# Graph network on one core: six of the 416 gathered chunks of the first convolution fetched row by row by SyncE

**Profiler page.** How to read it: one execution, slowest core, us unless ns; L and a number is a source line. 1 busy time by engine, 2 the same in 40 slices (tenths; PEclk the granted TensorE clock), 3 DMA queues, 4 the chain that set the end, 5 groups by cost and what they waited for, 6 DMA issues and landing times. The chain is left out here.

```text
span 2742.4 us, 37671 instructions
## 1 busy us (share of the span) xinstructions
PE 2158.2 (79%) x8811; PEld 1397.4 (51%) x8811; DVE 1917.5 (70%) x6111; ACT 1038.9 (38%) x2316; POOL 1784.7 (65%) x1866
## 2 busy tenths in 40 slices
PE   6999766677666998777977588888887688888886
PEld 3555344444334455333333466666665566666664
DVE  8999678867766437655575567776778577777777
ACT  2777530000002330000000555656662655666653
POOL 1777477777773256777776277777771577777770
PEclk7999868787887999766576777887888778788888
DMA  2323233333333564433333344444441444444441
GB/s 86 93 84 95 92 97 105 106 106 105 105 105 99 172 223 146 124 117 114 105 96 95 119 131 132 139 132 136 134 125 38 147 133 130 139 133 139 133 113 48
DMA packets 161909, 320.25 MB, mean 117 GB/s; under 512 B 35670, under 2 KB 101125, under 8 KB 161740
## 3 DMA queue, kind: packets, MB, share of 16 engines
q0 software_dynamic: 86112, 222.25, 28.8%
q1 hardware_dynamic: 73874, 94.14, 10.3%
q10 hardware_dynamic: 1754, 1.83, 0.2%
HBM read 261.64 MB, written 56.45 MB: 116 GB/s over the span
## 5 line engine op out<-in xcount | busy, mean ns | idle before, releaser
L2040 POOL DMA_INDIRECT p_rows<-node_table,by_dst_take x832 | 790.8, 950 | 379.3 <-issue 246.7
L2255 PE MATMUL p_bank<-p_rows,p_hots 128*128 128x272 f32 x1664 | 602.1, 505 | 71.9 <-DVE p_rows L2080 71.4
L2071 DVE TENSOR_TENSOR acc<-acc,p_bank 128x272 f32 x832 | 358.4, 431 | 254.1 <-issue 123.2
L1877 POOL DMA_INDIRECT a_rows<-feature_table,by_src_take x416 | 402.6, 968 | 158.3 <-issue 125.7
L872 POOL DMA_INDIRECT a_rows<-feature_table,by_src_take x416 | 399.6, 961 | 152.8 <-issue 119.4
L642 DVE TENSOR_TENSOR acc<-acc,a_bank 128x256 f32 x832 | 348.8, 419 | 184.3 <-PE a_bank L1978 124.3
L2255 PEld LDWEIGHTS p_bank<-p_rows,p_hots 128*128 128x128 f32 x1664 | 370.6, 243 | 187.9 <-issue 79.6
L1978 PE MATMUL a_bank<-a_rows,a_hots 128*128 128x256 f32 x832 | 359.1, 551 | 85.9 <-DMA a_rows<-feature_table,by_src_take 36.6
L618 DVE TENSOR_SCALAR a_hots<-col,by_src_local,weight 128x128 f32<-128x128 f32 x848 | 297.4, 352 | 107.3 <-issue 63.1
L904 PE MATMUL a_bank<-a_rows,a_hots 128*128 128x256 f32 x832 | 296.1, 483 | 81.0 <-DMA a_rows<-feature_table,by_src_take 47.6
L1978 PEld LDWEIGHTS a_bank<-a_rows,a_hots 128*128 128x128 f32 x832 | 175.7, 252 | 269.5 <-DVE a_hots L618 177.0
(11 more groups left out here) (456 smaller groups left out, 2944.4 us busy)
## 6 DMA issues: line engine op xcount, KB each, us to landing
p_lists<-local_rows SPq DMA_DIRECT2D x52, 512.0 KB, 4.0
feature_table<-f_y SPq DMA_DIRECT2D x25, 896.0 KB, 4.2
feature_table<-a_y SPq DMA_DIRECT2D x25, 896.0 KB, 4.2
a_rows<-feature_table,by_src_take POOLq DMA_INDIRECT x832, 2.7
p_rows<-node_table,by_dst_take POOLq DMA_INDIRECT x832, 2.8
node_table<-h SPq DMA_DIRECT2D x10, 660.0 KB
x_sb<-in_x SPq DMA_DIRECT2D x12, 256.0 KB
sorted_codes<-code_i,dest POOLq DMA_INDIRECT x187
```

Source lines behind the costliest of these rows:

```text
L1877: pool.indirect_dma_start(rows[:, c % DEEP, :], None, table, bass.IndirectOffsetOnAxis(ap=E.take[:, c:c + 1], axis=0)).then_inc(landed[c % ...
L2040: pool.indirect_dma_start(rows[:, c % SLOTS, 0:HROW], None, node_table, bass.IndirectOffsetOnAxis(ap=E.take[:, c:c + 1], axis=0)).then_inc ...
L2071: v.tensor_tensor(part, part, banks[c % BANKS][:, 0:ACCW], ALU.add).then_inc(added, 1)
L2255: pe.matmul(banks[c % BANKS][:, 0:ACCW], hot[:, c % SLOTS, :], rows[:, c % SLOTS, :], start=True, stop=True).then_inc(summed, 1)
```

**Starting point.**

- time, median of 3 runs: 2742.8 us (2738.77 to 2753.8)
- profiled execution, its own time: 2744.15 us
- profiled execution, span: 2742.4 us
- granted TensorE clock, mean share of full speed: 0.805
- TensorE matmul busy: 2158.2 us (79%)
- VectorE busy: 1917.5 us (70%)
- GpSimd busy: 1784.7 us (65%)
- ScalarE busy: 1038.9 us (38%)
- gathers of the first convolution (L872), first and last start: 327.3 us and 852.4 us

**Computes.**

```python
def graph_conv(x, row, col, etype, W):
    idx = row * N_EDGE_TYPE + etype
    gathered = x[col]
    s = jax.ops.segment_sum(gathered, idx, num_segments=N * N_EDGE_TYPE)
    cnt = jax.ops.segment_sum(jnp.ones((col.shape[0],), x.dtype), idx, num_segments=N * N_EDGE_TYPE)
    col_data = s / jnp.maximum(cnt, 1.0)[:, None]
    return col_data.reshape(N, N_EDGE_TYPE * C) @ W
...
h = silu(dual_gn(x, batch_id, gn1_w, gn1_b))
h = graph_conv(h, row, col, edge_type, conv1_w)
h = silu(dual_gn(h, batch_id, gn2_w, gn2_b))
h = graph_conv(h, row, col, edge_type, conv2_w)
x = layernorm(x + (h + x))
x = layernorm(x + two_attention_layers(x))
```

**Modification.** Six chunks (72, 136, 200, 264, 328 and 392) are left out of GpSimd's loop. SyncE copies the row numbers of the six chunks to a small list in DRAM, laid out chunk by chunk. For each of the six it loads the 128 numbers into one partition of SBUF, reads them 16 at a time into registers, and starts 128 DMAs, each of one 1 KB row at a register's address in the table, into place k of `x_sb`. It starts a chunk's DMAs when those of the chunk before have landed. TensorE waits for all 128 rows of such a chunk and takes them from `x_sb`. GpSimd's wait on TensorE's count stays where it was, also in the turns where it leaves a chunk out.

```diff
--- before.py
+++ after.py
@@ -41,6 +41,7 @@
 EXTRA = 48
 DEEP = 64
 AHEAD = 48
+HAND = range(72, CHUNKS, 64)
 SPANS_C = -(-CHUNKS // P)
 TROWS = BLOCKS * P
 TCODE = 4096
@@ -851,24 +852,45 @@
     act.copy(blocks_of(acc), S.zeros[:, 0:ACCW].unsqueeze(1).to_broadcast([P, BLOCKS, ACCW])).then_inc(cleared, 1)
 
 
-def first_convolution(nc, S, E, sem, name, table, acc, counts):
+def first_convolution(nc, S, E, sem, name, table, acc, counts, x_sb, hand_list):
 
 
 
 
     hot_ready, added, done, cleared = sem(name + "hot"), sem(name + "added"), sem(name + "done"), sem(name + "cleared")
     arrived = [sem(f"{name}arrived{u}") for u in range(AHEAD)]
+    listed, loaded, fetched = sem(name + "listed"), sem(name + "loaded"), sem(name + "fetched")
     with ExitStack() as ctx:
         hot = ctx.enter_context(nc.sbuf_tensor(name + "hots", [P, PAIR, P], FP32))
         rows = ctx.enter_context(nc.sbuf_tensor(name + "rows", [P, AHEAD, CH], FP32))
+        hand_at = ctx.enter_context(nc.sbuf_tensor(name + "hand_at", [1, 2, P], INT32))
         T = TypeWeights(nc, ctx, sem, name + "t_", E, counts)
         banks = [ctx.enter_context(nc.psum_tensor(f"{name}bank{u}", [P, 512], FP32)) for u in range(GRP // 2)]
         with nc.Block() as block:
+            @block.sync
+            def _(sp):
+                sp.dma_start(hand_list.rearrange("i p -> p i"), E.take[:, HAND[0]::HAND.step], allow_slow_non_contiguous=True).then_inc(listed, 16)
+                sp.wait_ge(listed, 16)
+                regs = [sp.alloc_register(f"{name}row{u}") for u in range(16)]
+                for k in range(len(HAND)):
+                    if k:
+                        sp.wait_ge(fetched, 16 * P * k)
+                    sp.dma_start(hand_at[0:1, k % 2, :], hand_list[k:k + 1, :]).then_inc(loaded, 16)
+                    sp.wait_ge(loaded, 16 * (k + 1))
+                    for p in range(0, P, 16):
+                        sp.load(regs, hand_at[0:1, k % 2, p:p + 16])
+                        at = [sp.snap(r, min_val=0, max_val=TYPES * TROWS - 1) for r in regs]
+                        for u in range(16):
+                            sp.dma_start(x_sb[p + u:p + u + 1, k, :], table[bass.ds(at[u], 1), :]).then_inc(fetched, 16)
+                sp.wait_ge(fetched, 16 * P * len(HAND))
+
             @block.gpsimd
             def _(pool):
                 for c in range(CHUNKS):
                     if c % GRP == 0 and c >= AHEAD:
                         pool.wait_ge(done, c + GRP + RING - AHEAD)
+                    if c in HAND:
+                        continue
                     pool.indirect_dma_start(rows[:, c % AHEAD, :], None, table,
                                             bass.IndirectOffsetOnAxis(ap=E.take[:, c:c + 1], axis=0)).then_inc(arrived[c % AHEAD], 16)
 
@@ -900,8 +922,13 @@
                         T.tensor(pe, S, None, i * 2 + (u // HALF + 2), g, True)
                     pe.wait_ge(hot_ready, c + 1)
                     pe.wait_ge(added, c + 1)
-                    pe.wait_ge(arrived[c % AHEAD], 16 * (c // AHEAD + 1))
-                    pe.matmul(banks[u % len(banks)][:, 0:CH], hot[:, u % PAIR, :], rows[:, c % AHEAD, :], start=True, stop=True).then_inc(done, 1)
+                    if c in HAND:
+                        source = x_sb[:, HAND.index(c), :]
+                        pe.wait_ge(fetched, 16 * P * (HAND.index(c) + 1))
+                    else:
+                        source = rows[:, c % AHEAD, :]
+                        pe.wait_ge(arrived[c % AHEAD], 16 * sum(n not in HAND for n in range(c % AHEAD, c + 1, AHEAD)))
+                    pe.matmul(banks[u % len(banks)][:, 0:CH], hot[:, u % PAIR, :], source, start=True, stop=True).then_inc(done, 1)
                     if u % G4 == G4 - 1:
                         T.tensor(pe, S, i * 8 + (g + 8), i * 2 + (u // HALF + 2), g, False)
 
@@ -2310,6 +2337,7 @@
     node_table = nc.dram_tensor("node_table", [BLOCKS * P, HROW], FP32).ap()
     edge_codes = nc.dram_tensor("edge_codes", [COLS, P], INT32).ap()
     sorted_codes = nc.dram_tensor("sorted_codes", [P * CHUNKS, 1], INT32).ap()
+    hand_list = nc.dram_tensor("hand_list", [len(HAND), P], INT32).ap()
     local_rows = nc.dram_tensor("local_rows", [CHUNKS, P], BF16).ap()
     with ExitStack() as ctx:
         S = Shared()
@@ -2361,7 +2389,7 @@
                         prepare(nc, S, by_src, sem, x, src, dst, edge_type_7, x_sb, N, sorted_codes, w_sb, L0_gnn_conv1_w, w_loaded)
                         typed_features(nc, S, sem, "f0_", N, w_sb, w_loaded, feature_table, by_src, counts, sorted_codes, scattered_i)
                 with Semaphores(nc) as sem:
-                    first_convolution(nc, S, by_src, sem, "a0_", feature_table, acc, counts)
+                    first_convolution(nc, S, by_src, sem, "a0_", feature_table, acc, counts, x_sb, hand_list)
             with Semaphores(nc) as sem:
                 second_convolution(nc, S, by_src, by_dst, M, layers, sem, "a1_", L0_gnn_gn2_w, L0_gnn_gn2_b, L0_gnn_conv2_w,
                                    feature_table, edge_codes, local_rows, acc, x, x_sb, src, dst)
```

**After the run.** Run time stayed within half a per cent, down by 0.32%.

| | before | after |
|---|---|---|
| time, median of 22 runs each | 2745.1 us | 2736.9 us (2728.6 to 2748.6) |
| ratio, 95% interval | | 0.9968 (0.9958 to 0.9979) |
| profiled execution, span | 2742.4 us | 2736.9 us |
| granted TensorE clock | 0.805 | 0.794 |
| stage of the change, barrier to barrier | 534.8 us | 525.9 us |

What follows compares the result with a forecast made beforehand. GpSimd's gathers were taken to bound the changed stage, with SyncE's fetches hidden. 2742.8 us before, minus 7.5 for six gathers, plus 1 for denser DMA traffic, gave 2736 us; range 2722 to 2790.

Steps and rivals of the forecast that it cites:

- GpSimd sets the pace, 0.946 + 0.30 us a gather; six cost 7.5 us.: In the changed stage GpSimd's gathers set the pace at 1.25 us a chunk; removing six saves 7.5 us, 0.27% of the kernel.
- TensorE and VectorE have room to follow.: In 80 us of the stage TensorE is busy 57 us and VectorE 56 us, so both can follow a somewhat faster GpSimd.
- SyncE needs 55 to 75 us a chunk against 80 us, and stays hidden.: SyncE's 128 row DMAs take 55 to 75 us a chunk; GpSimd passes 64 chunks in 80 us, so SyncE stays ahead.
- The denser traffic takes back about 1 us.: The added row DMAs make DMA traffic denser, which takes back about 1 us of the gain.
- The strongest way to the other side: SyncE's register-addressed issues take 0.9 us, TensorE waits, stage ends near 1068 instead of 858 us: 2950 us; slower overall: chance 0.25.

**Why the prediction was right, and where two of its terms missed.**

The main cause: in this stage GpSimd's indirect DMAs, the gathers, are the bottleneck, one every 1.25 us, and six of them are gone, while SyncE fetches their rows without anyone waiting for them. The stage became 8.9 us shorter, 7.7 of them between the first and the last gather. With all 416 gathers and SyncE's fetches both kept, where nothing reads the fetched rows, the ratio to the kernel before was 0.9999 (0.9984 to 1.0014); with 22 gathers left out and none fetched the kernel took 30 us less (22 to 38), where 22 x 1.25 = 27.5 us.

- *"GpSimd sets the pace, 0.946 + 0.30 us a gather; six cost 7.5 us."* Right. From first to last start the gathers took 517.4 us instead of 525.1, 7.7 us less.
- *"TensorE and VectorE have room to follow."* Right. In the 80 us from 540 us on they are busy 55.0 and 58.1 us after the change, and GpSimd's waits for TensorE are 6.1 us in the stage, as before (7.0).
- *"SyncE needs 55 to 75 us a chunk against 80 us, and stays hidden."* Right, at 69.3 us, and TensorE waited for SyncE's rows nowhere. The 0.32 us between two plain DMAs of 1 KB was a sound lower bound; with the address in a register it was 0.42 us between two rows, and the loads of the registers took the average to 0.51 us. One thing had no term: SyncE's first row went out 18.0 us after the stage had opened, behind the copy of the list. It cost nothing, since the first chunk had landed by 413.3 us and TensorE took it at 447.7 us. The margin was real but not wide: with eight chunks fetched, 48 apart, which GpSimd passes in 60 us, the kernel was 38 us slower and TensorE waited 82.3 us for SyncE's rows.
- *"The denser traffic takes back about 1 us."* Not seen: with all gathers and the row traffic the gathers spanned 525.2 us against 525.1 without it, in one trace of each. The DMA engines' busy share moved from 0.36 to 0.37 in 80 us of the stage, so they had room. The Trainium skill, "DMA: Bandwidth & Descriptors", section "Issuing engines are not separate DMA queues", says that DMAs of all issuers run interleaved on the same 16 DMA engines, and that issuing on several engines at once saves only issue time. The trace agrees with the second part: what was saved between the first and the last gather is 7.7 us, about the issue time of six gathers. That the transfers of the two issuers interleave is not shown by these numbers.
- *The end of the stage* was not in the sum. It gave another 1.3 us: from the last gather's start to the barrier 8.2 us before and 6.9 us after. It is GpSimd's own drain that ends there, not TensorE or VectorE. These are the drains of the kernel before (duration in ns, start us):

```profile
L866 POOLq DRAIN  x1: 22072/22072/22072, 838.4 to 838.4; - x1
...
L866 DVEq DRAIN  x1: 278/278/278, 856.2 to 856.2; - x1
```

and of the kernel after:

```profile
L869 POOLq DRAIN  x1: 20767/20767/20767, 833.8 to 833.8; - x1
...
L869 DVEq DRAIN  x1: 276/276/276, 851.6 to 851.6; - x1
```

GpSimd's drain ends at 860.5 us before and 854.6 after, 4.0 and 2.7 us behind VectorE's. With 416 gathers and the row traffic this tail was 8.2 us, with six left out and no traffic 6.9. So the 1.3 us go with leaving out the gathers and not with SyncE's traffic. It is no simple count of them: with 22 left out the tail was 6.2 us, but with eight left out and fetched by SyncE the drain ended 4.9 us after the last gather's start. Why it shortens stays open.
- The gain was put at 6.5 us and measured as 8.8 us (5.8 to 11.5), in the stage by itself 8.9. Two missed terms account for the difference: 1.0 us to be taken back that wasn't seen, and 1.3 us at the end of the stage that weren't counted. The interval of the whole time is too wide to tell either by itself; they are read from the stage in single traces. That the forecast time of 2736 us lies within 1 us of the measured 2736.9 is partly luck, since it stood on 2742.8 us for the kernel before, whose median over more runs is 2745.1.
- *The strongest way to the other side* (0.9 us a row, the stage over 200 us longer) failed on its first step: a register in the address added no long wait, an issue was 0.225 us and a row 0.51 us in all. The rest of its mechanism is sound: when SyncE's rows did come late, with eight chunks fetched, TensorE, which takes chunks in order, stood still until they had landed, 82.3 us in six places.

**What to carry to other kernels.**

When one engine's DMA issues set a stage's pace, moving some of them to an idle queue saves about their issue time (here 1.25 us a gather of 128 rows, 7.7 us for six), even if the idle queue needs some 50 times as long for the same rows. Before moving them, compare the busy engine's time between two moved pieces with the idle queue's time for one: 80 us against 69 us gained 0.3%, 60 us against 69 us lost 1.4%. Count the idle queue's start-up too, here 18 us before the first row. To see a gain of 0.3% in a profile, compare the stage between its barriers, since other stages of this kernel varied by several microseconds from one execution to the next.

**What the runs showed of the hardware.**

- A DMA of one 1 KB row whose address is in a register cost 0.225 us of issue on SyncE's queue, plus 0.029 us for a move and 0.037 us for register arithmetic, and two such DMAs started 0.42 us apart; loading 16 registers from SBUF took 1.23 us each time. All in all it was 0.51 us a row, and it did not change when TensorE was waiting for the rows (0.51 us with eight chunks too).
- GpSimd's gathers kept 0.946 us each, with 768 row DMAs from SyncE beside them or without. The Trainium skill, "DMA: Bandwidth & Descriptors", section "SWDGE vs HWDGE vs iDMA", says that SyncE's DMAs don't use the SBUF rings that GpSimd fills with descriptors. The trace shows no rings, but it fits: neither the duration nor the 0.30 us between two gathers moved.
- GpSimd's drain at the end of the stage ended 2.7 to 4.0 us after every other engine's, 5.8 to 7.1 us after the last gather's own end, in the kernels before and after.
- One gather early in the stage, the 18th or 19th, took 5.5 to 6.7 us instead of 0.946 in all six kernels measured here (6.72 before, 6.64 after); its cause is not known.
